# A gated cross-attention layer with its feed-forward part: merged attention sums, three score banks and another pipeline order

**Trace summary.** How to read it: one execution, slowest core, us unless ns; L and a number is a source line. 1 busy time by engine, 2 the same in 40 slices (tenths; PEclk the granted TensorE clock), 3 DMA queues, 4 the chain that set the end, 5 groups by cost and what they waited for, 6 DMA issues and landing times.

```text
span 232.2 us, 6003 instructions
## 1 busy us (share of the span) xinstructions
PE 204.6 (88%) x1885; PEld 121.7 (52%) x1885; DVE 194.8 (84%) x501; ACT 179.4 (77%) x313; POOL 51.8 (22%) x50
## 2 busy tenths in 40 slices
PE   0818998899999999999999999999999899899991
PEld 0816664454545455545555454444567466466561
DVE  7497779989989999899899899998587969969545
ACT  2076399999999999999999999868866683884860
POOL 5051204322422241233124222120220020100000
PEclk9975559999999999999999999999999999999997
DMA  2989010210211121112102110100000200200202
GB/s 58 244 259 363 5 49 25 72 47 28 72 49 52 41 71 48 35 58 70 47 25 69 48 61 32 48 4 1 0 4 0 90 4 0 90 0 22 68 3 90
DMA packets 17501, 13.68 MB, mean 59 GB/s; under 512 B 5840, under 2 KB 17232, under 8 KB 17488
## 3 DMA queue, kind: packets, MB, share of 16 engines
q1 hardware_dynamic: 15872, 13.37, 17.8%
q10 hardware_dynamic: 1616, 0.14, 0.5%
HBM read 4.86 MB, written 2.10 MB: 30 GB/s over the span
## 4 chain that ended last, share of the span: by engine, by line
PE 40%; DVE 35%; issue 13%; ACT 4%; DMA 4%; DVEq 2%; POOL 1%; SPq 0%; ACTq 0%; POOLq 0%
DVE NM L638 12%; PE PO L851 6%; PE PS L837 6%; PE PQ L828 5%; PE PT L1039 4%; DVE QT L668 4%; DMA CTX<-in_ctx 4%; PE PS L910 4%; DVE YS L785 2%; PE PT L845 2%; DVE HP L633 2%; DVE RC L676 2%; PE PM L863 2%; PE PX L1039 2%; PE PO L1039 2%
## 5 line engine op out<-in xcount | busy, mean ns | idle before, releaser
L638 DVE TENSOR_REDUCE NM<-PS 128x4 f32<-128x512 f32 x128 | 86.5, 679 | 9.8 <-PE PS L837 8.8
L404 ACT ACTIVATE P<-PT 128x512 f32<-128x512 f32 x128 | 74.7, 609 | 3.4 <-PE PT L845 2.7
L845 PE MATMUL PT<-QT,KTT 64*128 64x512 f16 x128 | 49.2, 388 | 1.2 <-ACT P L404 1.1
L837 PE MATMUL PS<-KTS,QT 64*128 64x128 bf16 x512 | 47.0, 226 | 2.9 <-DVE NM L638 1.3
L837 PEld LDWEIGHTS PS<-KTS,QT 64*128 64x128 f16 x512 | 28.3, 97 | 37.2 <-DVE NM L638 28.0
L300 POOL TENSOR_TENSOR QS<-Q,QS 128x768 f16<-128x768 f32 x16 | 26.3, 1644 | 43.2 <-ACT QS L410 43.2
L851 PE MATMUL PO<-P,V 128*32 128x512 f32 x256 | 34.1, 605 | 0.0
L633 DVE TENSOR_TENSOR HP<-HF,HP 128x512 f16<-128x512 f32 x32 | 22.4, 702 | 12.3 <-ACT HP L374 12.1
L365 ACT ACTIVATE HF<-PS,UN 128x512 f32<-128x512 f32 x24 | 16.5, 689 | 18.1 <-PE PS L910 16.1
L313 POOL TENSOR_TENSOR X<-X,AO 128x256 f32 (+1 forms) x16 | 11.6, 726 | 65.9 <-DVE AO L682 65.9
L910 PE MATMUL PS<-XT,UT 128*128 128x512 f16 x96 | 24.2, 379 | 0.0
(11 more groups left out here) (112 smaller groups left out, 291.1 us busy)
## 6 DMA issues: line engine op xcount, KB each, us to landing
X<-in_x SPq DMA_DIRECT2D x4, 512.0 KB, 7.7
KTS<-KTA SPq DMA_DIRECT2D x16, 128.0 KB, 2.0
KTT<-KTA SPq DMA_DIRECT2D x16, 128.0 KB, 2.0
V<-VA SPq DMA_DIRECT2D x16, 128.0 KB, 2.0
out<-X SPq DMA_DIRECT2D x16, 128.0 KB, 1.7
UW<-in_L_ffn_up_weight SPq DMA_DIRECT2D x1, 1024.0 KB, 6.4
DW<-in_L_ffn_down_weight SPq DMA_DIRECT2D x1, 1024.0 KB, 10.0
QT<-MT SPq DMA_DIRECT2D x32, 8.0 KB
```

What stands on the lines that cost most here:

```text
L404: nc.scalar.activation(P[par][:, c, :], PT_[c % 2][:, :], ACT.Exp, scale=SCALE).then_inc(exp_done, 1)
L638: nc.vector.tensor_reduce(NM[par][:, c // 4, c % 2, c // 2 % 2, :], PS_[c % 2][:, :].rearrange("p (g t) -> p g t", g=G), AX.X, ALU.max, ne ...
L837: last = nc.tensor.matmul(PS_[c % 2][:, g * 128:(g + 1) * 128], QT[par][rows, c // 2, g * 128:(g + 1) * 128], KTS[par][rows, c // 2, :], s ...
L845: nc.tensor.matmul(PT_[c % 2][:, :], KTT[par][rows, c // 2, :], QT[par][rows, c // 2, :], start=True, stop=True).then_inc(t_done, 1)
```

**Timings so far.**

| what | value |
|---|---|
| median of three runs | 231.69 us |
| the profiled execution | 234.16 us, its span 232.2 us |
| PE busy over the span | 204.6 us (88%) |
| DVE busy over the span | 194.8 us (84%) |
| ACT busy over the span | 179.4 us (77%) |
| busy in the stretch 60 to 80 us, attention in its steady state | PE 18.66, DVE 18.85, ACT 18.86 of 20 us |
| busy in the stretch 190 to 210 us, feed-forward | PE 19.24, DVE 15.89, ACT 14.19 of 20 us |
| transfers of the context in the chain that ended last | 1.79 to 10.78 us |
| first score matmuls in that chain | at 19.63 us |

**Task.**

```python
# x: 16 batches x 128 tokens x 256; ctx: 16 x 128 x 64; 32 query heads, 8 key heads, D = 8
q = layernorm(x); k = v = ctx                      # G = 4 query heads share one key head
scores = einsum('bkgsd,bktd->bkgst', qh, kh) / sqrt(8)
attn   = softmax(scores, axis=-1)
x = x + tanh(g_xattn) * einsum('bkgst,bktd->bkgsd', attn, vh)
hidden = relu((layernorm(x) @ sign(up_w).T) * up_scale)          # 256 -> 1024
x = x + tanh(g_ffn) * ((hidden @ sign(down_w).T) * down_scale * output_scale)   # 1024 -> 256
```

**Change tried.** The attention steps and the feed-forward groups are written out in full in place of hardware loops. There are three score banks, taken in turn over all 128 heads, and scores are issued two heads ahead; the bank `PM` is gone, and its uses go to `PX`. Each batch's eight key heads are summed into one bank: heads 0 to 3 start it and heads 4 to 7 add to it, in the other half of each 32 rows (`VA` holds zeros there). So each batch has one copy out by ACT, one turning back of four transposes and one reciprocal in place of two of each. The normalised queries (`Q`, `QS`) have two buffers and are made three steps ahead; the stacked queries (`QT`) have three. Scores and shifted scores read `KTA`, and sums read `VA`, without the copies by DMA. The first batch of `x` is loaded by itself, and its queries are made and stacked ahead of most of the keys; later key transposes go to steps 0 to 2, the signs of the weights to steps 0 to 3, and all four transposes of the signs to steps 14 and 15.

```diff
-        QT = [sb(f"QT{i}", [128, JP, G * 128], fp16) for i in range(2)]
+        QT = [sb(f"QT{i}", [128, JP, G * 128], fp16) for i in range(3)]
-        PS_ = [pb(f"PS{i}", [128, 512], fp32) for i in range(2)]
+        PS_ = [pb(f"PS{i}", [128, 512], fp32) for i in range(3)]
...
-            def scores(b, c, par):
+            def scores(u):
+                b, c = u // NC, u % NC
...
+                if u >= 3:
+                    pe.wait_ge(max_done, u - 2)
                 rows = slice(64 * (c % 2), 64 * (c % 2) + 64)
                 for g in range(G):
-                    last = nc.tensor.matmul(PS_[c % 2][:, g * 128:(g + 1) * 128],
-                                            QT[par][rows, c // 2, g * 128:(g + 1) * 128],
-                                            KTS[par][rows, c // 2, :], start=True, stop=True)
+                    last = nc.tensor.matmul(PS_[u % 3][:, g * 128:(g + 1) * 128],
+                                            QT[b % 3][rows, c // 2, g * 128:(g + 1) * 128],
+                                            KTA[rows, b, c // 2 * 128:c // 2 * 128 + 128], start=True, stop=True)
...
-            def sums(b, hf, par):
+            def sums(b, hf):
+                pe.wait_ge(exp_done, NC * b + 4 * hf + 4)
...
                 for c in range(4):
-                    last = nc.tensor.matmul(PO[32 * c:32 * c + 32, :], V[par][:, 4 * hf + c, :],
-                                            P[par][:, 4 * hf + c, :], start=True, stop=True)
+                    j = 4 * hf + c
+                    last = nc.tensor.matmul(PO[32 * c:32 * c + 32, :], VA[:, b, j * 32:j * 32 + 32],
+                                            P[b % 2][:, j, :], start=hf == 0, stop=hf == 1)
...
+            def normalise(b):
+                dve.wait_ge(otr_done, b + 1)
+                nc.vector.reciprocal(RC[b % 2][:, :, :, :], by_head[:, :, :, :, D]).then_inc(rc_ready, 1)
...
+                for s in range(2):
+                    last = nc.vector.tensor_tensor(
+                        AO[b % 2][:, s, :, :, :].rearrange("p c g d -> p g c d"), by_head[:, :, :, s, 0:D],
+                        RC[b % 2][:, :, :, s:s + 1].to_broadcast([128, G, 4, D]),
+                        ALU.mult)
...
+            warm(PX, 14)
+            keys(0)
+            stack(0, 0, QBANK[0])
+            stack(0, 1, QBANK[1])
+            keys(1)
+            scores(0)
+            scores(1)
+            pe.wait_ge(k_out[1], 1)
+
+            for t in range(-1, B + 1):
                 for c in range(NC):
+                    if NC * (t + 1) + c + 2 < NC * B:
+                        scores(NC * (t + 1) + c + 2)
+                    if has(t, 0):
+                        shifted(t, c)
...
+                    if t in (0, 1) and c in (1, 6):
+                        sign(0, 2 * t + c // 6)
...
+                    if t in (2, 3) and c in (1, 6):
+                        sign(1, 2 * (t - 2) + c // 6)
```

More of the change, by code:

```diff
@@ L41, in flamingo_kernel @@
     NC = KVH
-    PIPE = 2
     es = ExitStack()
@@ L172, in flamingo_kernel, with halves_of @@
         block = es.enter_context(nc.Block())
[L176 to L186, removed]
         STAT = (slice(0, 1), slice(1, GB)) + tuple(slice(n * GB, n * GB + GB) for n in range(1, NG))
         KROWS = (slice(0, GB * KVH), slice(GB * KVH, B * KVH))
[L193 to L198, removed]
         def has(t, d):
[L202 to L207, removed]
+            return 0 <= t + d < B
+        def halves_of(b):
+            return 2 if b == 0 else b + 2
         @block.sync
@@ L232, in shift_rows @@
[L232 to L267, removed]
@@ L268, in _ @@
-            steps(sp, step)
+            load_tokens(2)
+            sp.dma_start(UW[:, :, :], up_w.rearrange("(k p) f -> p k f", p=128)).then_inc(ld_w[0], 16)
+            for n in range(3, NG + 1):
+                load_tokens(n)
+            sp.dma_start(DW[:, :, :], down_w.rearrange("(c p) h -> p c h", p=128)).then_inc(ld_w[1], 16)
+            for b in range(B):
+                for hf in range(2):
+                    sp.wait_ge(mt_ready, 2 * b + hf + 1)
+                    sp.dma_start(QT[b % 3][ONE:128:32, 2 * hf:2 * hf + 2, :], MT[hf][:, :]).then_inc(m_ld[hf], 16)
@@ L293, in inverse_roots, with low_queries @@
                                         ALU.pow).then_inc(rs_ready, 1)
[L295 to L307, removed]
+            def low_queries(b, rows):
+                nc.gpsimd.tensor_tensor(
+                    QS[b % 2][:, rows, 1, 0:ONE].rearrange("p h (r d) -> p h r d", d=D),
+                    Q[b % 2][:, rows, :].rearrange("p h (o d) -> p h o d", o=1).to_broadcast(
+                        [128, rows.stop - rows.start, 3, D]),
+                    QS[b % 2][:, rows, 0, 0:ONE].rearrange("p h (r d) -> p h r d", d=D),
+                    ALU.subtract).then_inc(lo_ready, 1)
@@ L315, in _ @@
-            steps(pool, step)
-            with pool.Fori(0, NG - 1) as n:
-                pool.wait_ge(ve2_ready, n + 2)
+            for n in range(1, NG):
+                pool.wait_ge(ve2_ready, n + 1)
                 nc.gpsimd.tensor_tensor(RS2[:, :], VE2[:, :], HALF[:, 0:GB], ALU.pow).then_inc(rs2_ready, 1)
@@ L354, in sign, with layer_norm, high_queries, stacked_out @@
                 nc.scalar.activation(WS[n][:, w], WF[n][:, w], ACT.Sign).then_inc(sign_done, 1)
-            act.wait_ge(ld_g, 32)
-            nc.scalar.activation(TX[:, :], GX[:, :], ACT.Tanh).then_inc(tx_ready, 1)
-            nc.scalar.activation(TF[:, :], GF[:, :], ACT.Tanh).then_inc(tx_ready, 1)
+            def layer_norm(b, n):
+                act.wait_ge(nb_ready, n + 1)
+                if b >= 2:
+                    act.wait_ge(lo_ready, halves_of(b - 2))
+                for side in range(2):
+                    nc.scalar.activation(
+                        Q[b % 2][:, :, :].rearrange("p (j g s) d -> p j g s d", j=JP, s=2)[:, :, :, side, :],
+                        X[:, b, :].rearrange("p (j s g d) -> p j s g d", j=JP, s=2, d=D)[:, :, side, :, :],
+                        ACT.Identity, bias=NB1[:, b:b + 1], scale=RS1[:, b:b + 1]).then_inc(q_ready, 1)
+            def high_queries(b, rows):
+                act.wait_ge(q_ready, 2 * b + 2)
+                if b >= 2:
+                    act.wait_ge(qtr_done, 2 * b - 2)
+                nc.scalar.copy(QS[b % 2][:, rows, 0, 0:ONE].rearrange("p h (r d) -> p h r d", d=D),
+                               Q[b % 2][:, rows, :].rearrange("p h (o d) -> p h o d", o=1).to_broadcast(
+                                   [128, rows.stop - rows.start, 3, D])).then_inc(hi_ready, 1)
+            def stacked_out(b):
+                act.wait_ge(qtr_done, 2 * b + 1)
+                if b >= 3:
+                    act.wait_ge(t_done, NC * (b - 3) + 4)
+                nc.scalar.copy(QT[b % 3][:, 0:2, :].rearrange("p a n -> p (a n)"),
+                               PQh[:, 0:1024]).then_inc(qt_ready[0], 1)
             def hidden(n, k, first, more):
@@ L391, in step @@
[L391 to L394, removed]
-                    if tt is None or tt >= -1:
-                        act.wait_ge(lo_ready, t + 2)
-                    layer_norm(t + 2)
+            layer_norm(0, 0)
+            for r in range(2):
+                high_queries(0, slice(16 * r, 16 * r + 16))
+            act.wait_ge(ld_g, 32)
+            nc.scalar.activation(TX[:, :], GX[:, :], ACT.Tanh).then_inc(tx_ready, 1)
@@ L398, in step @@
+            nc.scalar.activation(TF[:, :], GF[:, :], ACT.Tanh).then_inc(tx_ready, 1)
+            layer_norm(1, 1)
+            high_queries(1, slice(0, QH))
+            act.wait_ge(qtr_done, 2)
+            nc.scalar.copy(QT[0][:, 2:4, :].rearrange("p a n -> p (a n)"),
+                           QBANK[1][:, 0:1024]).then_inc(qt_ready[1], 1)
+            keys_out(1)
+            for t in range(-1, B + 1):
                 for c in range(NC):
-                    if has(tt, 0):
+                    if has(t, 0):
@@ L413, in step @@
-                    if tt == -2:
-                        if c == 1:
+                    if c == 2 and has(t, -1):
+                        act.wait_ge(pv_done, 2 * t)
+                        nc.scalar.copy(OS[(t - 1) % 2][:, :], PO[:, :]).then_inc(os_ready, 1)
+                    if c == 3 and has(t, 2):
+                        stacked_out(t + 2)
+                    if c == 4 and has(t, 3):
+                        layer_norm(t + 3, 1 if t + 3 < GB else (t + 3) // GB + 1)
+                    if c == 5 and has(t, 3):
+                        high_queries(t + 3, slice(0, QH))
@@ new lines, in _ @@
+            statistics(0, 0)
+            aggregates(0)
+            high_rest(0)
+            offsets(0)
+            dve.wait_ge(k_r1, 1)
+            nc.vector.tensor_copy(KP[:, KROWS[0], 0, D:2 * D], KR[:, KROWS[0], :]).then_inc(k_mid, 1)
+            low_twice(0)
+            for b in range(1, GB):
+                statistics(b, 1)
+            aggregates(1)
+            keys_out(0)
+            offsets(1)
```

(119 more changed lines are left out.)

519 lines of the change are left out of this document (161 added, 358 removed).

**Outcome.** Run time went up by 3.5%.

The changed kernel took 241.43 us (median of 4 runs, 239.33 to 245.57) against 232.62 us for the kernel before: a ratio of 1.035, 95% interval 1.022 to 1.047. It is slower, where the forecast was 219.5 us. Some executions of a kernel are slower by 1.5% or more than its fastest; all medians here count them, and the ratios leave them out.

What follows compares the result with a forecast made beforehand. No engine alone bounded the kernel before; after merging, DVE was to become the bound at 7.4 us a step. Sum: 231.7 - 8.5 (steps) - 5 (start) + 1 (signs) + 0.3 (end) = 219.5 us, between 212 and 228 us.

Steps and rivals of the forecast that it cites:

- The work left to DVE and ACT: Per batch in the steady state, merging the sums leaves ACT near 6.9 us, PE near 6.9 us, DVE near 7.3 us.
- that term: DVE per batch: one reciprocal of two at 247 ns goes, the one left being longer, about 0.2 us less.
- The step that failed: Steady attention steps: DVE becomes the bound, kept nearly fed by third bank and earlier queries; 7.4 us, 0.6 us less.
- The rival: Attention steps: PE's and ACT's in-order queues stall over the shared bank, about 236 us; slower by over 1% chance 0.07.
- the gain of 8.5 us: Attention steps: 0.6 us less a step gives 8.5 us less over 14 steps.
- The start: Before the first steps: part of PE's work moves into steps 0 to 2, queries skip waiting behind keys; 5 us less.
- The first steps: Steps 0 to 3: the signs of the weights now lie wholly there on a nearly full ACT; 1 us back.
- The end and the feed-forward groups: End: two more weight transposes and their copies, nothing to 0.5 us, summed as 0.3; feed-forward groups stay as they are.

Runs made afterwards that it cites:

- the shorter trace: Trace of the kernel before with its attention steps and feed-forward groups written out in place of hardware loops: execution of 231.3 us, span 229.3 us; median 232.45 us, ratio 1.000.
- four such moves: Changed kernel, turning back four heads later: 250.66 us; two score banks with rows' own bank: turning back later 240.53, second half's rows earlier 242.69, both 238.25 us.

**Why the prediction was wrong.**

**The work left to DVE and ACT was sized right, PE's busy time was not.** The forecast said that merging the sums would leave DVE about 7.3 us, ACT 6.9 us and PE 6.9 us busy per batch. Measured over eight steps: DVE 57.95 / 8 = 7.2 us, ACT 56.29 / 8 = 7.0 us. PE is at 60.40 / 8 = 7.6 us in the changed kernel, more than the 59.51 / 8 = 7.4 us before; with two score banks and the maxima rows in a bank of their own it is at 54.24 / 8 = 6.8 us. One reciprocal of 32 columns takes 357 ns where two of 16 took 247 ns each, so that term was 0.14 us, not 0.2.

**The step that failed was "DVE becomes the bound, and the third bank and the earlier queries should keep it nearly fed: 7.4 us a step".** It took the busiest engine's time for the length of a step and never followed the waits around one step. The step came out at 8.36 us, 0.4 us more than the steady 7.96 us before and nearly 1 us more than forecast. Nothing was kept fed: in every step DVE stood 0.9 us for the turned sums and ACT 1.3 us for shifted scores.

**The main cause of the longer step, and the largest one found of the slower kernel, is the bank that the maxima rows and the turned-back sums now share.** The rows of the next batch may only be written once DVE has divided the sums of the batch before, and everything that PE does next stands behind them. This closes a ring: second half's sums, an exponential, ACT's copy, PE's turning back, DVE's reciprocal and division, maxima rows, first half's sums, and on to the second half. It is 8.4 us long in the trace, with PE idle 0.45 us in it for the division and DVE 0.9 us for the turned sums. Undoing the sharing alone was possible with two score banks: with the shared bank that kernel took 258.1 us, with a bank of their own for the rows 236.3 us, 21.8 us less, and its middle steps fell from 10.2 to 7.8 us. Part of the 21.8 us are a lower granted clock (0.90 against 1.00 in the middle steps) and scalings of the maxima held up by GpSimd (6.9 us), which the middle steps of the changed kernel don't have. The changed kernel, with three score banks, lies between at 241.4 us. So giving the third bank back to the rows wins 5.1 of the 8.8 us that the change lost: 0.5 us in each middle step (8.36 to 7.84 us), less what the last steps give back. Three score banks without the sharing were not tried, so the price of the sharing in the changed kernel itself is read from its waits and not measured alone.

**The shared bank is not all of the miss.** Without it a middle step still takes 7.84 us and not the forecast 7.4: PE then waits 0.7 us a step for the transfer of the maxima rows, and the round through ACT's copy, the turning back, the division and this transfer of 1.7 us closes the step.

**The rival was named and priced, and put too low.** The forecast's sentence on the other side was that turning back, maxima rows and scale work, sharing one bank, stall the ordered queues once per step by 0.8 us more than merging saves, which would give 236 us, with a chance of 0.07 for slower. In the middle steps that is what happened, at 0.4 to 0.5 us a step. Its sum was not right by its own terms: the forecast without the gain of 8.5 us is 228.0 us, and 0.8 us in each of 14 steps makes 239. The new waits stand in the changed kernel's code: the turning of the maxima rows has gained a wait for the division (`ao_ready`), and the turning back one for the rows' copy (`mt_ready`).

**The start.** Forecast was 5 us less, from key work moved behind the start and queries that no longer wait for keys. The first exponential came at 26.6 us, 6.8 us earlier than the 33.4 us of the traced execution before, and 4.3 us earlier than the 30.9 us of a shorter one of the same work. Those two differ in how long PE was at half clock, up to 35.3 and up to 22.8 us. The size is near the forecast; which of the two reasons gave it was not tried apart.

**The first steps.** Forecast was 1 us back, for ACT's signs. It was 7.9 us over six steps, the largest part of the loss. Of this about 6 x 0.5 = 3 us is what the later steps lose too. For the rest, three explanations were tried one by one. The signs: moved out of the first four steps, these took 37.9 us in place of 37.5. The statistics of the later batches: left out, steps 4 and 5 took 1.5 us less together, and steps 1 to 3 the same 10.0, 9.1 and 9.4 us. The shared bank: with two score banks and a bank of their own the six steps took 56.4 us, and 59.2 us with the bank shared. What stretches steps 0 to 3 is open. The later key transposes, which stand in PE's queue there, were not moved. PE's granted clock was 0.69 in step 0, with 6.8 us at half clock, where step 0 before had 0.90; from step 1 on it was 1.00. And three scalings of the maxima in steps 1, 2 and 4 took 1.3 to 1.6 us beside GpSimd, each in the chain, where before five took 0.3 to 0.7 us; but step 1 is as long with the statistics left out, where its scaling took 0.175 us.

**The end and the feed-forward groups.** Forecast was 0.3 us more and no change; measured 1.0 us more to the last exponential and 0.8 us less behind it (0.5 us less against the shorter trace). The sum is as forecast, the parts are not told apart.

**What the loops cost: nothing that shows.** With only the loops written out, the kernel before took 232.5 us, ratio 1.000 (0.995 to 1.004).

Also open is why the kernel with the rows' own bank is still 1.4% slower than the kernel before. Its middle steps are level; the loss is in its first six steps (6.3 us more) and its last ones (3.5 us more), against 6.8 us gained at the start, by the trace of the longer execution before. In that kernel, turning back later, rows earlier, and both, gave 240.5, 242.7 and 238.3 us.

**What to carry to other kernels.**

In a software pipeline of engines that each work in order, the length of a step is the longest ring of waits, not the busiest engine's time; before adding up what a change saves, write down for each new wait who fulfils it, what that engine must have done first, and follow it until it comes back to the same instruction of the next step. A bank of PSUM with two users on different engines joins their chains: free a bank where its users do not sit on the path to each other, and price a third buffer against the sharing that pays for it. Moving one link of such a ring to another place is no cure by itself: none of four such moves here made the kernel faster, and in three of them the ring closed through a transfer. When two kernels are compared by one trace each, compare the traced executions with the medians first: here one trace would have put the gain at the start at 6.8 us, and another at 4.3.

**What the runs showed of the hardware.**

A DVE operation on 16 columns can take as long as a GpSimd operation beside it. DVE and GpSimd in the timeline of the changed kernel (start us, us, engine, line, operation; lines of the other engines are left out):

```profile
55.00 1.64 POOL L227 TENSOR_TENSOR QS<-Q,QS 128x768 f16<-128x768 f32 x1 [1.74 <-ACT QS L326]
...
55.10 1.56 DVE L560 TENSOR_SCALAR MP<-NM 128x16 f16<-128x16 f32 x1
...
56.70 0.18 DVE L564 SCALAR_TENSOR_TENSOR MP<-NM,MP 128x16 f16<-128x16 f32 x1
```

The scaling of the maxima took 1.56 us, and ended with GpSimd's subtraction; in the middle steps, with GpSimd idle beside it, it takes 0.175 us. The same happened at 45.24 us (1.43 us) and 73.83 us (1.31 us), each time inside the chain that ended last. By the Trainium skill's page "SBUF — State Buffer", section "Who interferes with whom", such an operation can use a port pair that DVE shares with GpSimd, and whichever issues second is blocked until the first has finished; the trace agrees for these subtractions. In the kernel before a scaling at 37.26 us took 0.175 us in the midst of a GpSimd operation of 1.0 us on the inverse roots (RS), so not every one held it up. In the middle eight steps of the changed kernel none of the 16 scalings was held up (all 175 ns), where before they took 377 ns on average, so this is no part of the loss there. In the kernel with two score banks and the shared bank it was: five of 16 took 1.55 to 1.57 us.

The transfer of the maxima rows, 8 KB, takes 1.7 us from DVE's copy to PE's start, as long as two and a half maxima. With two score banks and a bank of their own for the rows it stands in the chain in every middle step; only with the turning back later and the rows earlier at once is it out of it, and the steps are 8.1 us then.

PE's granted clock changed in the first steps, and not at the same times in each kernel. In the changed kernel (windows, as above):

```profile
26.60:30.10 3.50, 2.30 (x25) 1.27 (x24) 3.17 (x8) 3.36 (x7) 0.00 (x0) 0.99 0.01 2
30.10:36.90 6.80, 6.56 (x45) 3.25 (x46) 3.72 (x9) 3.88 (x8) 1.63 (x1) 0.50 0.01 1
```

Half clock is 1.2 GHz of 2.4. PE was busy 2.30 of 3.50 us before the clock fell. Eight sums took 1.71 us in the second window (from 32.56 us) and 0.86 us at full clock (from 38.32 us), so from 30.1 to 36.9 us a link of the ring that is on PE costs about twice as much.
